# Attention scores and context: one load of the high half for 64 moving columns, with the sum finished on ScalarE and VectorE

**Profile.** The page is one execution under the profiler, slowest core; times in us unless marked ns, Lnnn a source line. Parts: engine busy times, 40 slices in busy tenths (PEclk is TensorE's granted clock), DMA queues, the critical chain, the costliest instruction groups (busy, mean ns, idle before and its releaser), DMA issues.

```text
span 2567.8 us, 50346 instructions
## 1 busy us (share of the span) xinstructions
PE 2471.0 (96%) x21124; PEld 1321.3 (51%) x21124; DVE 1707.6 (67%) x2532; ACT 1329.0 (52%) x1392; POOL 634.5 (25%) x700
## 2 busy tenths in 40 slices
PE   3699999999999999999999999999999999999995
PEld 1245555555555555555555555555555555555553
DVE  6677667666666666666667666666666666666664
ACT  4756555555545544554455545554545445544552
POOL 1015444441003211222123212321232123211200
PEclk9799999999999999999999999999999999999997
DMA  7000010000000000000000000000000000000000
GB/s 302 1 17 22 21 42 22 21 34 25 16 20 28 15 12 12 20 15 11 11 20 15 11 11 20 15 11 11 20 15 11 11 20 15 11 11 20 8 9 17
DMA packets 21782, 60.73 MB, mean 24 GB/s; under 512 B 2929, under 2 KB 11249, under 8 KB 20721
## 3 DMA queue, kind: packets, MB, share of 16 engines
q1 hardware_dynamic: 19440, 51.89, 5.3%
q0 software_dynamic: 2304, 8.39, 0.9%
HBM read 32.75 MB, written 27.53 MB: 23 GB/s over the span
## 4 chain that ended last, share of the span: by engine, by line
PE 94%; DVE 3%; ACT 1%; DMA 1%; issue 0%; POOL 0%; DVEq 0%; POOLq 0%; ACTq 0%
PE pj L946 77%; PE ps_c L1025 4%; PE ps_s L1005 4%; PE ps_t L940 3%; PE ps_t L932 2%; PE pj L1064 2%; PE ps_s L1043 1%; DVE area L592 1%; ACT area L787 1%; DMA area<-in_table,idx_all 0%; ACT area L823 0%; ACT area L796 0%; DVE area L499 0%; DVE area L511 0%; DVE stat L491 0%
## 5 line engine op out<-in xcount | busy, mean ns | idle before, releaser
L946 PE MATMUL pj<-area 128*128 128x512 f16 x9216 | 2037.1, 381 | 23.3 <-DVE area L592 17.0
L946 PEld LDWEIGHTS pj<-area 128*128 128x128 f16 x9216 | 891.8, 98 | 1083.9 <-issue 47.1
L823 ACT ACTIVATE area<-d_hi 32x1024 f16<-32x1024 f16 x384 | 404.8, 1054 | 347.5 <-PE ps_s L1005 170.4
L511 DVE STREAM_TRANSPOSE area<-pj 128x512 f32<-128x512 f32 x288 | 308.6, 1073 | 201.5 <-PE pj L946 196.4
L398 POOL TENSOR_TENSOR area<-area,smax 128x1024 f32<-128x1024 f32 x48 | 91.7, 1911 | 1346.2 <-DVE smax L670 1346.2
L823 ACT ACTIVATE area<-area 32x1024 f16<-32x1024 f16 x380 | 400.6, 1054 | 9.4
L809 ACT ACTIVATE area<-ps_t 128x1024 f16<-128x1024 f32 x96 | 98.2, 1023 | 235.2 <-PE ps_t L940 235.2
L516 DVE SCALAR_TENSOR_TENSOR area<-area,biasT 128x1024 f32<-128x1024 f32 x144 | 188.4, 1308 | 5.2
L652 DVE SCALAR_TENSOR_TENSOR area<-pj,fac,area 128x512 f32<-128x512 f32 x96 | 67.6, 746 | 168.6 <-PE pj L1064 168.6
L910 ACT ACTIVATE hsT<-ps_s 128x128 f16<-128x128 f16 x48 | 13.3, 277 | 313.9 <-PE ps_s L1059 313.9
L373 POOL TENSOR_SCALAR rs<-mv 128x1 f32<-128x1 f32 x96 | 52.0, 542 | 429.5 <-DVE mv L495 429.4
(11 more groups left out here) (161 smaller groups left out, 1936.4 us busy)
## 6 DMA issues: line engine op xcount, KB each, us to landing
out_rows<-area SPq DMA_DIRECT2D x48, 512.0 KB, 2.6
area<-in_wq SPq DMA_DIRECT2D x2, 2048.0 KB, 13.4
area<-in_wk SPq DMA_DIRECT2D x2, 2048.0 KB, 24.4
area<-in_wv SPq DMA_DIRECT2D x2, 2048.0 KB, 33.5
area<-in_wb SPq DMA_DIRECT2D x2, 2048.0 KB, 41.8
area<-in_craw SPq DMA_DIRECT2D x32, 128.0 KB, 2.1
power_tables<-area SPq DMA_DIRECT2D x8, 288.0 KB, 2.1
area<-power_tables SPq DMA_DIRECT2D x32, 72.0 KB, 1.9
```

The lines of the kernel that those rows point to most:

```text
L511: v.transpose(dst, pj[u % 2][:, :].rearrange("p (b t) -> p b t", t=32)).then_inc(S["evac"], 1)
L823: a.activation(diag[q, part, :, q], src[q, :].rearrange("p (t b) -> p t b", b=32), ACT.Copy)\
L946: ins = t.matmul(dst, xT[:, x, k, :], w[:, k, y, HALF * half:HALF * (half + 1)], start=(k == 0 and a == 0), stop=(stop and k == KC - 1 and ...
```

**Starting point.**

| what | value |
|---|---|
| time, median of 3 runs | 2570.3 us (2570.07 to 2571.16) |
| the profiled execution: time, span | 2569.55 us, 2567.8 us |
| TensorE matmul busy | 2471.0 us, 96% of the span |
| VectorE, ScalarE, GpSimd busy | 1707.6 us (67%), 1329.0 us (52%), 634.5 us (25%) |
| chain that ended last: TensorE, VectorE, ScalarE | 94%, 3%, 1% |
| of that chain: projections and feed-forward (L946), context (L1025), scores (L1005) | 77%, 4%, 4% |
| TensorE's longest single waits: for ScalarE L787, VectorE L592, VectorE L499 | 17.5, 17.0, 14.4 us in total, in 2 or 3 times each |
| TensorE's wait at the context for the placed diagonal (ScalarE L823) | 13.2 us, once |

**Computes.**

```python
h = concatenate([tok(...), txt(...)], axis=1)
h = h + attn(layernorm(h), wq, bq, wk, bk, wv, bv)
h = h + ffn(layernorm(h), W_base, gate_W, A, B)

def attn(x, ...):                       # H = 32 heads of D = 32
    q, k, v = (x @ w.T + b for each)    # reshaped to (B, S, H, D)
    scores = einsum("bshd,bstd->bsht", q, k) / sqrt(D)
    probs = softmax(scores, axis=-1)
    return einsum("bsht,bstd->bshd", probs, v)
```

**Patch.** The high half of a group's diagonal is loaded once and meets 64 moving columns: the 32 high ones and the 32 low ones, whose sums land in two neighbouring blocks of 32 PSUM columns. The low half of the diagonal then meets the 32 high columns and accumulates into the second block. A group is two matmuls instead of three. ScalarE copies the second block to SBUF in two halves of the tile, and VectorE adds the first block to it, before the softmax and before the transpose of the context. The PSUM tensors of scores and context become one of twice the width, used in turn; the one-time sums of the weight scales move to another PSUM tensor (not shown), and the scores' difference from the maximum reads SBUF instead of PSUM.

```diff
@@ -172,11 +172,12 @@
         pj = [ctx.enter_context(nc.psum_tensor(f"pj{i}", [P, HALF], F32)) for i in range(2)]
-        ps_s = ctx.enter_context(nc.psum_tensor("ps_s", [P, D], F32))
-        ps_c = ctx.enter_context(nc.psum_tensor("ps_c", [P, D], F32))
+        ps_a = ctx.enter_context(nc.psum_tensor("ps_a", [P, 2 * D], F32))
         ps_t = ctx.enter_context(nc.psum_tensor("ps_t", [P, D], F32))
-        ps_g = ps_s[:, 0:NE + NL]
-        ps_hs = ps_s[:, HALF:HALF + NL].bitcast(F16)
+        ps_norm = (ps_a[:, D:2 * D], ps_t[:, :])
+        ps_g = ps_a[:, 0:NE + NL]
+        pair = ps_a[:, :].rearrange("p (t s g) -> p t s g", s=2, g=32)
+        ps_hs = ps_a[:, HALF:HALF + NL].bitcast(F16)
         names = """ids_in ph_in al_in bias_in gate_in lora_in const_in wq0_in wq1_in wk0_in wk1_in wv0_in wv1_in wb0_in wb1_in
@@ -656,12 +657,15 @@
                 if not (isinstance(j, int) and j == 0):
                     ffn_evac(j - 1, (s + 2) % 3)
-                sc3 = ps_s[:, :].rearrange("p (t g) -> p t g", g=32)
                 p3 = prob.rearrange("p (t g) -> p t g", g=32)
-                dve.wait_ge(S["scores"], j + 1)
-                v.tensor_reduce(smax[:, :], sc3, AX.X, ALU.max).then_inc(S["smax_d"], 1)
+                for k in range(2):
+                    dve.wait_ge(S["s_cross"], 2 * j + k + 1)
+                    tt = slice(16 * k, 16 * k + 16)
+                    v.tensor_tensor(p3[:, tt, :], pair[:, tt, 0, :], p3[:, tt, :], ALU.add).then_inc(S["s_both"], 1)
+                dve.wait_ge(S["s_both"], 2 * j + 2)
+                v.tensor_reduce(smax[:, :], p3, AX.X, ALU.max).then_inc(S["smax_d"], 1)
                 dve.wait_ge(S["smax_d"], j + 1)
-                v.tensor_tensor(p3, sc3, smax[:, :, None].broadcast_to([P, 32, 32]), ALU.subtract).then_inc(S["ssub"], 1)
+                v.tensor_tensor(p3, p3, smax[:, :, None].broadcast_to([P, 32, 32]), ALU.subtract).then_inc(S["ssub"], 1)
                 dve.wait_ge(S["sexp"], j + 1)
                 v.tensor_reduce(ssum[:, :], p3, AX.X, ALU.add).then_inc(S["ssum_d"], 1)
                 dve.wait_ge(S["ssum_d"], 2 * j + 1)
@@ -685,9 +689,14 @@
                     dve.wait_ge(S["dv_lo"], G * (j + 1))
                     evac(j + 1, 2)
-                dve.wait_ge(S["ctx_ps"], j + 1)
+                x3 = xn.rearrange("p (t h) -> p t h", h=32)
+                for k in range(2):
+                    dve.wait_ge(S["c_cross"], 2 * j + k + 1)
+                    tt = slice(16 * k, 16 * k + 16)
+                    v.tensor_tensor(x3[:, tt, :], pair[:, tt, 0, :], x3[:, tt, :], ALU.add).then_inc(S["c_both"], 1)
+                dve.wait_ge(S["c_both"], 2 * j + 2)
                 v.transpose(pT.rearrange("p (h d) -> p h d", d=32),
-                            ps_c[:, :].rearrange("p (t h) -> p h t", h=32)).then_inc(S["ctxT"], 1)
+                            xn.rearrange("p (t h) -> p h t", h=32)).then_inc(S["ctxT"], 1)
                 dve.wait_ge(S["ctxT"], j + 1)
                 v.scalar_tensor_tensor(h_buf[s], pT, fac[:, 4:5], h_buf[s], ALU.mult, ALU.add).then_inc(S["resid"], 1)
                 dve.wait_ge(S["resid"], j + 1)
@@ -808,6 +817,14 @@
                     act.wait_ge(S["proj"], before)
                 a.activation(xT[:, 0, :, :].rearrange("p k t -> p (k t)"), ps_t[:, :], ACT.Copy).then_inc(S[done], 1)
+            def cross(n, ready, dst, done):
+
+                for k in range(2):
+                    act.wait_ge(S[ready], 2 * n + k + 1)
+                    tt = slice(16 * k, 16 * k + 16)
+                    a.activation(dst.rearrange("p (t g) -> p t g", g=32)[:, tt, :], pair[:, tt, 1, :], ACT.Copy)\
+                        .then_inc(S[done], 1)
+
             def high_q(n):
                 act.wait_ge(S["biased"], 3 * n + 1)
                 a.activation(d_hi[:, :], qT, ACT.Copy).then_inc(S["q_hi"], 1)
@@ -832,7 +849,7 @@
                 place(1, q_lo, "dq_lo", quadrants)
             def place_v_hi(n, quadrants):
-                act.wait_ge(S["scores"], n + 1)
+                act.wait_ge(S["scores"], 2 * n + 2)
                 act.wait_ge(S["v_hi"], n + 1)
                 place(0, d_hi, "dv_hi", quadrants)
 
@@ -876,6 +893,7 @@
                 a.activation(expv, expv, ACT.Exp).then_inc(S["t_sin"], 1)
             def step(j, s, make, tok, more=True):
+                cross(j, "scores", prob, "s_cross")
                 place_v_hi(j, (0, 1))
                 act.wait_ge(S["ssub"], j + 1)
                 a.activation(prob, prob, ACT.Exp, scale=fac[:, 3:4]).then_inc(S["sexp"], 1)
@@ -888,7 +906,8 @@
                 place_v_lo(j, (1, 2, 3))
                 if more:
                     high_q(j + 1)
-                    act.wait_ge(S["ctx_ps"], j + 1)
+                cross(j, "ctx_ps", xn, "c_cross")
+                if more:
                     place_q_hi(j + 1)
                     place_q_lo(j + 1, (0, 1))
                     act.wait_ge(S["biased"], 3 * j + 5)
@@ -946,6 +965,16 @@
                         ins = t.matmul(dst, xT[:, x, k, :], w[:, k, y, HALF * half:HALF * (half + 1)],
                                        start=(k == 0 and a == 0), stop=(stop and k == KC - 1 and a == 2))
                 return ins
+
+            def attend(moving, done):
+
+                for tt in range(TQ):
+                    cols = slice(32 * tt, 32 * tt + 32)
+                    t.matmul(ps_a[:, 64 * tt:64 * tt + 64], diag[:, 0, tt, :], moving[:, :, cols], start=True, stop=False)
+                    ins = t.matmul(ps_a[:, 64 * tt + 32:64 * tt + 64], diag[:, 1, tt, :], moving[:, 0, cols],
+                                   start=False, stop=True)
+                    if tt % 16 == 15:
+                        ins.then_inc(S[done], 1)
             def project(n, u, before=None, chunks=range(KC)):
 
@@ -1000,15 +1030,12 @@
                 if not first:
                     pe.wait_ge(S["hs_d"], j)
                     pe.wait_ge(S["hst_sb"], j)
-                for tt in range(TQ):
-                    for x, y in PASSES:
-                        ins = t.matmul(ps_s[:, 32 * tt:32 * tt + 32], diag[:, x, tt, :], kT2[:, y, 32 * tt:32 * tt + 32],
-                                       start=((x, y) == (0, 0)), stop=((x, y) == (1, 0)))
-                ins.then_inc(S["scores"], 1)
+                    pe.wait_ge(S["c_both"], 2 * j)
+                attend(kT2, "scores")
+                if more:
+                    pe.wait_ge(S["x1_lo"], j + 2)
                 if first:
                     spread_norm(3)
-                if more:
-                    pe.wait_ge(S["x1_lo"], j + 2)
                 if tok:
                     tokgen(j - (NTEXT - 2))
                 if more:
@@ -1018,13 +1045,8 @@
                 pe.wait_ge(S["dv_hi"], G * (j + 1))
                 pe.wait_ge(S["dv_lo"], G * (j + 1))
                 pe.wait_ge(S["p_lo"], j + 1)
-                if not first:
-                    pe.wait_ge(S["ctxT"], j)
-                for tt in range(TQ):
-                    for x, y in PASSES:
-                        ins = t.matmul(ps_c[:, 32 * tt:32 * tt + 32], diag[:, x, tt, :], pT2[:, y, 32 * tt:32 * tt + 32],
-                                       start=((x, y) == (0, 0)), stop=((x, y) == (1, 0)))
-                ins.then_inc(S["ctx_ps"], 1)
+                pe.wait_ge(S["s_both"], 2 * j + 2)
+                attend(pT2, "ctx_ps")
                 if more:
                     project(j + 1, 3)
                     project(j + 1, 4)
@@ -1037,7 +1059,7 @@
                 if make:
                     transposes(j + 2, "xn1", "x1t_ps")
-                pe.wait_ge(S["ssub"], j + 1)
+                pe.wait_ge(S["c_both"], 2 * j + 2)
                 for k in range(KC):
                     for a, (x, y) in enumerate(PASSES):
                         ins = t.matmul(ps_g, x2T[:, x, k, :], ga_split[:, y, k, :],
```

More of the change, by code:

```diff
@@ L187, in build_kernel @@
         proj evac biased k_hi k_lo q_hi q_lo v_hi v_lo dq_hi dq_lo dv_hi dv_lo
-        scores smax_d ssub sexp ssum_d srec_d pnorm pT_d p_hi p_lo
-        ctx_ps ctxT resid stat2 rstd2 xn2 x2t_ps x2_hi x2_lo
+        scores s_cross s_both smax_d ssub sexp ssum_d srec_d pnorm pT_d p_hi p_lo
+        ctx_ps c_cross c_both ctxT resid stat2 rstd2 xn2 x2t_ps x2_hi x2_lo
         gate_ps lg gexp held_v held_p held_s moe_d hs_d hst_ps hst_sb ffn fev pool_c""".split()
@@ L475, in peaks @@
                 dve.wait_ge(S["turned"], turn_no + 1)
-                link(v.tensor_reduce(peak[0:n], ps_c[0:n, 0:P], AX.X, ALU.max))
+                link(v.tensor_reduce(peak[0:n], ps_norm[turn_no == 4][0:n, 0:P], AX.X, ALU.max))
                 v.tensor_scalar(spot[0:n, 0:n], ident[0:n, 0:n], peak[0:n], None, ALU.mult).then_inc(S["spot"], 1)
@@ L560, in scale_weight @@
                 gb = gmax[:, n:n + 1].bitcast(I32)
-                link(v.tensor_reduce(gmax[:, n:n + 1], ps_c[:, HALF:HALF + NQ], AX.X, ALU.max))
```

(8 more changed lines are left out.)

**Estimate beforehand.** The prediction took TensorE to bound the kernel: 2570 us less 64 us given back by cheaper matmuls plus 3 us of hand-over made 2509 us, most likely 2508 us, range 2490 to 2545 us.

**After the run.** The edit saved 1.3% of the run time.

The kernel after takes 2536.03 us (median; 2535.35 to 2536.41), against 2570.19 us for the kernel before in the same comparison: a ratio of 0.9868, with a 95% interval of 0.9855 to 0.988. That is 34 us faster, where the sum of the prediction had 61.

A forecast was written before the change was run, and what follows sets the result against it.

The forecast's parts named there:

- the way: Direction of the whole kernel's time: faster, chance 0.9; within 0.2% 0.03; slower 0.07.
- TensorE bounds the kernel: Whole kernel: TensorE is busy 96% of the span, so microseconds given back per tile count, less the longer hand-over.
- the hand-over: ScalarE copies and VectorE adds put behind the matmuls of scores and context; some 3 us added in all.
- A stage of 32 groups of matmuls: TensorE's scores and context stages: each falls from 2.41 to about 1.74 us; two stages of 48 tiles give 64 us.
- Copy and add: Behind each scores or context stage: halves of about 0.5 and 0.6 us, the first hidden, so about 1.3 us comes behind.
- the addition should stay hidden: In the loop: slack behind the context and three projections behind the scores cover the added copies and adds.
- The slack of 2.5 us: Behind the context: second norm's split ends at 1216.10, first wanted at 1218.64; set against about 1.3 us plus TensorE's lead.
- Only in the last two tiles: End of the run: with no projections left, the added copies and adds show, some 3 us.
- The strongest rival: In-order VectorE lacks slack; 1.3 to 2 us behind each of 96 stages reaches TensorE: about 2630 us; slower, chance 0.07.

**Why the prediction held, and why its sum was 27 us too low.**

The measured 2536 us lie in the range of 2490 to 2545 us, and the way was right. That the range held is in part luck: the sum had next to nothing for what was lost, and only the width of the range covered it. Of the steps:

- TensorE bounds the kernel, so what each tile gives back counts: right. With both sums left out and the new matmuls kept, the kernel took 2509 us. That this is also the prediction's sum for the whole change is chance: the sum had a gain of 64 us and 3 us for the hand-over, and the kernel without the hand-over gained 61.
- A stage of 32 groups of matmuls goes from 2.41 to 1.74 us, with 29 ns for a matmul of 64 columns: 1.76 us was measured; 62 us in 96 stages, 64 forecast. A straight line between the two rows that it named, 25.1 ns for 32 columns and 32.5 ns for 72, gives 31 ns; the 55 ns of a group leave some 30.
- Copy and add come to about 1.3 us behind each stage: near, 1.43 us behind the scores. But the step left out that the context's transpose would read SBUF in steps of 32 elements in place of PSUM: 1.97 us in place of 1.25 us in each tile. It kept the old price for the new operand.
- In the loop the addition should stay hidden: this is the step that failed, and it cost 21 of the 27 us. The slack of 2.5 us ahead of the split of the second norm was compared with the delay behind the context alone. VectorE works its list in order, and its spare time shows where it waits for TensorE: for the projections it waited 196 us in all before the change and 16 us after it. So the delay from the scores' sum was still there when the context came: a tile of text started its next transpose 2.0 us behind the context's start, and 0.66 us before. The two delays add up in one slack, together with the longer transpose and the time that TensorE runs ahead: in that tile the split came 2.35 us later behind the context's start and TensorE 0.64 us earlier, 2.99 us in all. And the slack was read in a tile with generated rows; tiles of text, shorter on TensorE by 2.0 us, had only 2.2 us. Most tiles of text lost 1.0 us each, tiles with generated rows 0.3 us.
- Only in the last two tiles does it show, some 3 us: the last tile lost 3.5 us against the kernel without sums, near the forecast; some 2 us more were lost ahead of the loop, which the sum did not have.
- The strongest rival, a VectorE without slack and 2630 us, was right in kind and not in size: each tile had 2.2 to 2.5 us of slack, and only what exceeded it reached TensorE.

The main cause of the shortfall is this shared slack on VectorE. With the scores' sum left out alone the kernel took 2513 us, with the context's sum left out alone 2512 us, without both 2509 us, with both 2536 us: each sum alone is almost free, and together they cost 27 us. What the longer transpose of strided SBUF has in it was tried too: with the context's sum written back to PSUM and transposed from there, and both sums kept, the kernel took 2517.6 us, so 18 of the 27 us came back.

What was not isolated: the scores' sum delays what follows not by its own time alone. With it, the split of the probabilities takes 1757 ns on average in place of 1432 ns. In 32 of the 48 tiles, before as after, it starts while a GpSimd operation is under way; it took 1.54 us on average in these before and 2.02 us after, and 1.22 us in the other 16 both times. What share of the 27 us this has was not tried.

**What to carry to other kernels.**

When a change gives the bounding engine less work and a helper more, take the slack at each place where the first waits for the second, in the shortest kind of tile, and set against it the sum of all delays on the helper's in-order list since it was last idle, plus what the bounding engine runs ahead. Delays of two stages that seem apart meet in one slack if the helper has too little pause between them. And price an operation again when its operand moves: the same transpose with the same stride took 0.7 us more from SBUF than from PSUM.

**What the runs showed of the hardware.**

VectorE's transpose of 128x1024 float32 took 1.25 us from contiguous SBUF and 1.19 to 1.25 us from PSUM in steps of 32 or 64 elements, and 1.97 us from SBUF in steps of 32. The transposes of the projections, which read PSUM in order and write SBUF in steps of 32 elements, took 1.07 us for half the size, 128x512, before the change and after it: more for each column, so steps in SBUF may cost on the writing side too, but no run isolated that. The Trainium skill's page "SBUF — State Buffer", in the section "Door 1: The DMA port swizzle (why `[64,N]` ≈ `[32,N]`)", says that SBUF is accessed in lines of 16 bytes and that each access to a new line pays a penalty; the 1.97 us agree with that. The same page of the Trainium skill gives PSUM lines of 8 bytes and says that access that is not contiguous slows matmuls there; for VectorE's reads of PSUM these runs show no penalty, with 1.19 to 1.25 us.

Rows of the timeline of the kernel after, VectorE and GpSimd in a tile with generated rows (L681 and L517 are VectorE's, both with two SBUF inputs):

```profile
1233.58 1.26 POOL L363 TENSOR_TENSOR area<-area 128x512 f32<-128x512 f32 x1
...
1233.91 2.02 DVE L681 TENSOR_TENSOR area<-area 128x1024 f16<-128x1024 f32 x1 [1.12 <-ACT area L905]
...
1236.92 1.05 POOL L366 TENSOR_TENSOR area<-area 128x512 f32<-128x512 f32 x1
1236.95 2.10 DVE L517 SCALAR_TENSOR_TENSOR area<-area,biasT 128x1024 f32<-128x1024 f32 x1
1238.06 2.13 POOL L368 TENSOR_TENSOR area<-area 128x512 f32<-128x512 f32 x1
```

L681 takes 2.02 us here and L517 2.10 us; the shortest of their kind in this run took 1.22 us. Each starts while a GpSimd operation is under way, and ends about 1.1 us after the end of that one (1235.93 against 1234.84, 1239.05 against 1237.97), nearly the length of a whole operation. The Trainium skill's page "SBUF — State Buffer", in the section "SBUF: two separate sides", says that VectorE with two SBUF inputs and a GpSimd operation that reads SBUF exclude each other from a shared pair of ports for a whole instruction; these rows agree, with 2.02 and 2.10 us in place of 1.22. So a shift of 1 us on VectorE can turn into more, by what it comes to lie beside.
